# A message-passing layer on one core: sums of two neighbouring groups formed in halves of the TensorE array's columns, one-hot as the loaded operand, steps of four and three tiles

**Trace summary.** The page is one execution under the profiler, slowest core; times in us unless marked ns, Lnnn a source line. Parts: engine busy times, 40 slices in busy tenths (PEclk is TensorE's granted clock), DMA queues, the critical chain, the costliest instruction groups (busy, mean ns, idle before and its releaser), DMA issues.

```text
span 3558.2 us, 90188 instructions
## 1 busy us (share of the span) xinstructions
PE 3367.2 (95%) x22072; PEld 2940.6 (83%) x22072; DVE 2587.3 (73%) x6230; ACT 1749.9 (49%) x5837; POOL 2689.8 (76%) x2808
## 2 busy tenths in 40 slices
PE   7799999999999999999999999999999999999998
PEld 6788888888888888888888888888888888888887
DVE  8677777777777777777777777777777777777774
ACT  5355555544445444444444444444544444444443
POOL 8777777777777777777777777777777777777776
PEclk9999999999999999999999999999999999999997
DMA  9533333333333333333333333333333333333333
GB/s 281 115 110 105 105 105 108 107 101 101 98 104 99 100 101 100 104 98 100 101 99 102 99 100 100 98 105 99 101 99 101 103 98 100 100 100 105 101 100 100
DMA packets 269474, 378.34 MB, mean 106 GB/s; under 512 B 86612, under 2 KB 150789, under 8 KB 268310
## 3 DMA queue, kind: packets, MB, share of 16 engines
q0 software_dynamic: 89344, 180.86, 19.3%
q1 hardware_dynamic: 179622, 194.55, 17.7%
q10 hardware_dynamic: 464, 2.43, 0.4%
HBM read 360.48 MB, written 17.02 MB: 106 GB/s over the span
## 4 chain that ended last, share of the span: by engine, by line
PE 52%; POOL 20%; issue 13%; DMA 9%; ACT 3%; DVE 2%; POOLq 0%; ACTq 0%; DVEq 0%
PE ps L1119 23%; POOL gath L459 20%; PE ps L1103 11%; PE ps L1095 10%; DMA gath<-b_table,idx 9%; PE ps L1152 2%; PE ps L1109 2%; DVE gath L832 2%; ACT gath L564 1%; PE ps L1069 1%; ACT work L574 1%; PE ps L1110 1%; PE ps L1129 0%; PE ps L1159 0%; ACT idx L548 0%
## 5 line engine op out<-in xcount | busy, mean ns | idle before, releaser
L459 POOL DMA_INDIRECT gath<-b_table,idx x2736 | 2617.2, 957 | 839.3 <-issue 789.5
L1119 PE MATMUL ps<-h_tab,p_hot 128*128 128x480 f32 x6720 | 1685.6, 398 | 0.0
L1119 PEld LDWEIGHTS ps<-h_tab,p_hot 128*128 128x128 f32 x6720 | 1250.0, 194 | 178.7
L574 ACT ACTIVATE work<-ps,work 128x96 f32<-128x96 f32 x3360 | 848.7, 344 | 482.5 <-PE ps L1119 475.7
L564 ACT ACTIVATE gath<-gath 128x512 f32<-128x512 f32 x684 | 431.8, 631 | 1167.0 <-DVE gath L832 1164.6
L1103 PEld LDWEIGHTS ps<-onehot,gath 128*128 128x128 f32 x5472 | 685.0, 193 | 273.7 <-ACT gath L564 237.0
L832 DVE TENSOR_TENSOR gath<-ps,gath 128x512 f32<-128x512 f32 x684 | 473.1, 692 | 601.5 <-DMA gath<-b_table,idx 595.8
L1103 PE MATMUL ps<-onehot,gath 128*128 128x48 f32 x5472 | 740.3, 279 | 149.4 <-ACT gath L564 145.9
L1095 PE MATMUL ps<-rhs,lhs 96*128 96x128 f32 x5472 | 789.4, 289 | 12.8 <-DVE lhs L824 12.8
L1095 PEld LDWEIGHTS ps<-rhs,lhs 96*128 96x128 f32 x5472 | 685.6, 197 | 12.9 <-issue 12.9
L824 DVE TENSOR_SCALAR_CACHE_REDUCE lhs<-nodes 48x512 f32<-48x512 f32 x684 | 509.0, 744 | 35.4 <-issue 8.6
(11 more groups left out here) (106 smaller groups left out, 1612.6 us busy)
## 6 DMA issues: line engine op xcount, KB each, us to landing
nodes<-dst_row SPq DMA_DIRECT2D x782, 96.0 KB
lhs<-in_edge_t SPq DMA_DIRECT2D x684, 64.0 KB
gath<-b_table,idx POOLq DMA_INDIRECT x2736
work<-key_row SPq DMA_DIRECT2D x84, 256.0 KB, 3.6
rhs<-a_table SPq DMA_DIRECT2D x684, 24.0 KB
work<-in_edge_t SPq DMA_DIRECT2D x196, 32.0 KB
b_table<-nodes SPq DMA_DIRECT2D x7, 512.0 KB, 3.4
a_table<-nodes SPq DMA_DIRECT2D x7, 512.0 KB, 5.4
```

The lines of the kernel that those rows point to most:

```text
L459: pool.indirect_dma_start(gath[:, u, t, :], None, b_table, bass.IndirectOffsetOnAxis(ap=idx[:, u, t:t + 1], axis=0)).then_inc(gathered[u], 16)
L574: m = nc.scalar.activation(p_sel[:, t % 2, RUN_COLS * q + j, :], ps_run[:, r % 2, j * split:(j + 1) * split], ACT.Copy, scale=p_mask[:, RU ...
L1119: mm = nc.tensor.matmul(ps_run[:, r % 2, :].rearrange("p (j w) -> p j w", j=RUN_COLS), p_hot[:, t % 2, i, :], h_parts[:, first:first + BLO ...
```

**Starting point.**

| | before |
|---|---|
| median of 3 runs | 3554.46 us (3552.52 to 3558.19) |
| profiled execution, its time | 3560.11 us |
| profiled execution, its span | 3558.2 us |
| TensorE busy, matmul | 3367.2 us (95%) |
| TensorE busy, weight load | 2940.6 us (83%) |
| VectorE busy | 2587.3 us (73%) |
| ScalarE busy | 1749.9 us (49%) |
| GpSimd busy | 2689.8 us (76%) |
| mean granted TensorE clock, share of full | 0.976 |

**Task.**

```python
h = jnp.maximum(_layernorm(x, axis=-1), 0.0)
# the layer, with x = h
x_i = x[dst]
x_j = x[src]
tmp = jnp.concatenate([x_i, x_j, edge_attr], axis=1)
h = jax.nn.relu(tmp @ W1 + b1)
msg = h @ W2 + b2
out = jax.ops.segment_sum(msg, dst, num_segments=N_NODES)
# then the residual
x = x + out
```

**Modification.** The sums of two neighbouring gathered groups are now formed together. The one-hot (128 edges by 48 nodes) is the loaded operand and the rectified rows (128 edges by 128 hidden) are streamed, where before the rows were loaded and the one-hot was streamed. The first group of the pair writes PSUM partitions 0 to 47, the second 64 to 111, and the matmuls of the two alternate. ScalarE copies the result to SBUF (`keep_sums`), TensorE transposes it (`turn_sums`), and VectorE copies the transposed sums for `fold`. Steps hold four and three tiles in turn, so that a cycle has 28 gathered tiles and 4 picked ones; there are 96 cycles, 11 early groups and 14 lead tiles. In all 2,702 tiles are gathered (2,736 before) and 95 groups are picked by `run_p` (84 before). The sums of a pair come every second step, so the slots of two steps come free together. The fold and the addition to the output stand two steps later, and TensorE waits for that addition before it transposes.

```diff
-EARLY = 14
-EARLY_A = 36
-EARLY_B = 20
+EARLY = 11
+EARLY_A = 32
+EARLY_B = 12
 LEAD = 4
+STEP_TILES = (4, 3)
+TWO_STEPS = sum(STEP_TILES)
+LEAD_TILES = LEAD // 2 * TWO_STEPS
+GATHER_TILES = PERIOD // 2 * TWO_STEPS
+CYCLE_TILES = GATHER_TILES + TILES
+CYCLES = 96
+ALL_TILES = EARLY * TILES + LEAD_TILES + CYCLES * CYCLE_TILES - TILES
...
-        ps_sum = ps[:, 2, 0:2 * WIN]
-        ps_out = ps[0:feat, 3, 0:2 * WIN]
+        ps_sum = ps[:, 2, 0:hidden]
+        ps_sum_t = ps[:, 3, 0:P]
+        ps_out = ps[0:feat, 3, P:P + 2 * WIN]
...
+        def step_tiles(k):
+            return STEP_TILES[k % 2]
...
             # GpSimd, gather_group
-                for t in range(TILES):
+                for t in range(step_tiles(k)):
...
             # ScalarE
+            def keep_sums(k, it):
+                act.wait_ge(summed, it * PERIOD + k + 1)
+                nc.scalar.copy(sums_n, ps_sum[0:e_row + WIN, :]).then_inc(sums_kept, 1)
...
-                    if k >= SLOTS:
-                        take_idx(k, it)
...
+                    if j % 2 == 0:
+                        keep_sums(k - 3, it)
+                        take_idx(k, it)
+                        take_idx(k + 1, it)
...
             # VectorE
             def copy_sums(k, it):
-                dve.wait_ge(summed, it * PERIOD + k + 1)
-                nc.vector.tensor_copy(sums[:], ps_sum).then_inc(sums_copied, 1)
+                dve.wait_ge(sums_turned, it * (PERIOD // 2) + k // 2 + 1)
+                nc.vector.tensor_copy(sums, ps_sum_t.rearrange("p (h w) -> p h w", h=2)[:, :, 0:WIN]
+                                      ).then_inc(sums_copied, 1)
...
-                        add_out(k - 4, it, after, beside)
+                        add_out(k - 6, it, after, beside)
...
             # TensorE
             def make_z(k, it):
                 s, u = it * PERIOD + k, k % SLOTS
                 pe.wait_ge(hott_ready, s + 1)
-                for t in range(TILES):
+                if k >= 2:
+                    pe.wait_ge(z_added, s - 1)
+                for t in range(step_tiles(k)):
...
             def make_sums(k, it):
-                s, u = it * PERIOD + k, k % SLOTS
-                pe.wait_ge(r_ready, s + 1)
+                u = (k - 1) % SLOTS
+                pe.wait_ge(r_ready, it * PERIOD + k + 1)
                 for t in range(TILES):
-                    mm = nc.tensor.matmul(ps_sum[:, k % 2 * WIN:(k % 2 + 1) * WIN], gath[:, u, t, :], onehot[:, u, t, :],
-                                          start=(t == 0), stop=(t == TILES - 1))
-                mm.then_inc(summed, 1)
+                    for h in range(2):
+                        n = STEP_TILES[h]
+                        if t < n:
+                            mm = nc.tensor.matmul(ps_sum[h * e_row:h * e_row + WIN, :], onehot[:, u + h, t, :],
+                                                  gath[:, u + h, t, :], start=(t == 0), stop=(t == n - 1))
+                mm.then_inc(summed, 2)
+
+            def turn_sums(k, it):
+                pe.wait_ge(sums_kept, it * (PERIOD // 2) + k // 2 + 1)
+                nc.tensor.transpose(ps_sum_t[:, 0:e_row + WIN], sums_n, ident[0:e_row + WIN, 0:e_row + WIN]
+                                    ).then_inc(sums_turned, 1)
...
-                    make_sums(k - 3, it)
-                    if j == 3 and ends_e:
-                        make_sums_tail(place_e(c - 1, it))
+                    if j % 2 == 0:
+                        make_sums(k - 3, it)
...
                     if not final:
                         run_p(j, c, it)
-                    if j % 2 == 0:
-                        fold(k - 3, it)
+                    if j % 2:
...
+                        if k > 5:
+                            pe.wait_ge(out_added, it * PERIOD + k - 5)
...
+                    if j % 2:
+                        turn_sums(k - 4, it)
+                    if j % 2 == 0 and k >= 6:
+                        fold(k - 5, it)
```

More of the change, by code:

```diff
@@ L37, in gnn @@
     e_cols = TILES * P
-    groups = n_tiles // TILES
-    true_tiles = n_tiles - 3
+    cycles = CYCLES
+    groups = EARLY + LEAD + cycles * (PERIOD + 1) - 1
+    true_tiles = n_tiles - 1
     n_edges = true_tiles * P
-    cycles = (groups + 1 - EARLY - LEAD) // (PERIOD + 1)
     items = cycles - 1
@@ L66, in gnn @@
     assert chunks * chunk_tiles == node_tiles and chunk_tiles == 2 * units
-    assert groups * e_cols == edge_cols and EARLY + LEAD + cycles * (PERIOD + 1) == groups + 1 and cycles > EARLY + 5
+    assert n_tiles == ALL_TILES and cycles > EARLY + 5
     assert BLOCKS * PARTS >= node_tiles and RUN_COLS * split <= BANK and runs == PERIOD
@@ L151, in gnn @@
             "p (a t) -> p a t", a=5)
-        early_parts = [(early_a[:, t:t + 12, :], t, 12) for t in range(0, EARLY_A, 12)] + [
-            (early_b[:, t:t + 10, :], EARLY_A + t, 10) for t in range(0, EARLY_B, 10)]
+        early_parts = [(early_a[:, t:t + 8, :], t, 8) for t in range(0, EARLY_A, 8)] + [(early_b, EARLY_A, EARLY_B)]
+        spare = h_tmp[:].rearrange("p b j f -> p (b j f)")
+        b2_deg = spare[0:e_row + WIN, 0:4 * feat].rearrange("p (b f) -> p b f", b=4)
+        sums_n = spare[0:e_row + WIN, 4 * feat:4 * feat + hidden]
         p_dst_bc = nodes[e_row:e_row + WIN, 0:e_cols]
@@ L170, in gnn @@
         p_mask = part(PARTS * TILES).rearrange("p (j t) -> p j t", t=TILES)
+        sums = part(2 * WIN).rearrange("p (h w) -> p h w", h=2)
+        gen_msg = part(feat)
         p_key = part(e_cols)
@@ L251, in group_of, with within, tile_of, p_tile @@
             return EARLY + LEAD + k // PERIOD * (PERIOD + 1) + k % PERIOD + it * (PERIOD + 1)
+        def step_tiles(k):
+            return STEP_TILES[k % 2]
+        def within(k):
+            return k // 2 * TWO_STEPS + k % 2 * STEP_TILES[0]
+        def tile_of(k, it):
+            if k < LEAD:
+                return early_tiles + within(k)
+            k -= LEAD
+            return early_tiles + LEAD_TILES + k // PERIOD * CYCLE_TILES + within(k % PERIOD) + it * CYCLE_TILES
+        def p_tile(c, it):
+            return early_tiles + LEAD_TILES + GATHER_TILES + (c + it) * CYCLE_TILES
+        kinds = 8
+        def by_kind(rows):
+            a, b = early_tiles, early_tiles + LEAD_TILES
+            c = b + (cycles - 1) * CYCLE_TILES
+            first, n = STEP_TILES[0], CYCLE_TILES
+            early = rows[:, 0:a].rearrange("p (g t) -> p g t", t=TILES)
+            lead = rows[:, a:b].rearrange("p (j t) -> p j t", t=TWO_STEPS)
+            whole = rows[:, b:c].rearrange("p (c t) -> p c t", t=n)
+            steps = whole[:, :, 0:GATHER_TILES].rearrange("p c (j t) -> p c j t", t=TWO_STEPS)
+            last = rows[:, c:c + GATHER_TILES].rearrange("p (j t) -> p j t", t=TWO_STEPS)
+            return (early, lead[:, :, 0:first], lead[:, :, first:], steps[:, :, :, 0:first], steps[:, :, :, first:],
+                    whole[:, :, GATHER_TILES:], last[:, :, 0:first], last[:, :, first:])
+        def bases_by_kind(row):
+            a, b = EARLY, EARLY + LEAD
+            c = b + (cycles - 1) * (PERIOD + 1)
+            lead = row[:, a:b].rearrange("p (j h) -> p j h", h=2)
+            whole = row[:, b:c].rearrange("p (c g) -> p c g", g=PERIOD + 1)
+            steps = whole[:, :, 0:PERIOD].rearrange("p c (j h) -> p c j h", h=2)
+            last = row[:, c:groups].rearrange("p (j h) -> p j h", h=2)
+            return (row[:, 0:a], lead[:, :, 0], lead[:, :, 1], steps[:, :, :, 0], steps[:, :, :, 1], whole[:, :, PERIOD],
+                    last[:, :, 0], last[:, :, 1])
         def fills(k, it):
@@ L349, in store_front, with load_tail @@
                     sp.nop()
-            def load_tail(g, place, first=False):
+            def load_tail(g, tile, place, first=False):
                 if not first:
                     sp.wait_ge(p_z_ready, place)
-                sp.dma_start(p_dst_bc, dst_flat[:, ds(g * e_cols, e_cols)].partition_broadcast(WIN)).then_inc(p_dst_in, 16)
-                sp.dma_start(p_lhs[feat:e_row, :], edge_t[0:edge_feat // 2, ds(g * e_cols, e_cols)]).then_inc(p_loaded, 16)
-                sp.dma_start(p_lhs[e_row + WIN:P, :], edge_t[edge_feat // 2:edge_feat, ds(g * e_cols, e_cols)]
+                sp.dma_start(p_dst_bc, dst_flat[:, ds(tile * P, e_cols)].partition_broadcast(WIN)).then_inc(p_dst_in, 16)
+                sp.dma_start(p_lhs[feat:e_row, :], edge_t[0:edge_feat // 2, ds(tile * P, e_cols)]).then_inc(p_loaded, 16)
+                sp.dma_start(p_lhs[e_row + WIN:P, :], edge_t[edge_feat // 2:edge_feat, ds(tile * P, e_cols)]
                              ).then_inc(p_loaded, 16)
@@ L642, in _ @@
                 rectify(k - 3, 0)
+                if k % 2 == 0:
+                    keep_sums(k - 3, 0)
             act.wait_ge(flag_ready, 1)
@@ L734, in find_bases @@
                 dve.wait_ge(dst_in, 16)
-                firsts = dst_sb[0:1, :].rearrange("p (g t) -> p g t", t=TILES)[:, :, 0]
```

(122 more changed lines are left out.)

77 lines of the change are left out of this document (39 added, 38 removed).

**Estimate beforehand.** The prediction took GpSimd's gathers as the bound, TensorE just below: 96 cycles x 35.4 us + 128 us of start and end = 3526 us. It forecast 3525 us, range 3485 to 3665 us.

**Effect.** About level: a run takes 0.37% more time than it did.

| | before | after |
|---|---|---|
| median of 9 runs | 3556.55 us (3552.52 to 3560.64) | 3569.55 us (3566.42 to 3572.55) |
| profiled execution, time / span | 3560.11 / 3558.2 us | 3560.47 / 3558.6 us |
| TensorE busy, matmul / weight load | 3367.2 / 2940.6 us | 3403.5 / 2827.1 us |
| VectorE, ScalarE, GpSimd busy | 2587.3, 1749.9, 2689.8 us | 2800.3, 1955.4, 2667.9 us |
| mean granted TensorE clock | 0.976 | 0.993 |

The ratio is 1.0037, with a 95% interval of 1.0026 to 1.0047: the change makes the kernel slower by 0.37%, or 13 us, where 3525 us was forecast. The profiled execution of the changed kernel was some 9 us faster than its median, and that of the kernel before 4 us slower than its own, so that the two traces differ by only 0.4 us in span, where the times differ by 13 us.

A forecast was written before the change was run, and what follows sets the result against it.

The forecast's parts named there:

- the only slower way that was priced: Sums of a pair: halves run in turn, 1.7 us a pair; TensorE needs 37.1 us a cycle, near 3690 us; slower 0.35.
- GpSimd sets the pace in the steady stage: Steady stage: GpSimd's gathers (759.7 us) and gaps (241.8 us) fill 1000 us; TensorE is close behind, busy 953 us.
- The halves run side by side: Sums of a pair on TensorE: if halves overlap, about 0.96 us a pair, saving some 4.3 us a cycle.
- Slots freed two at a time cost GpSimd little: Slots after a pair's last gather: over 6 us to free, against 8.8 us of next gathers; about 2 us to spare.
- A gather costs 1.263 us, whatever runs beside it: GpSimd in each cycle: 28 gathers at the earlier mean of 1.263 us need 35.4 us.
- 96 cycles of 35.4 us and 128 us of start and end: Whole kernel: GpSimd's cycles plus start and end sum to 3526 us.
- TensorE needs 34.3 us in every cycle: TensorE per cycle: from 38.5 us, less four tiles of z and overlapped sums, plus transposes; just below GpSimd's 35.4 us.

**Why the prediction was wrong.**

**The main cause of the measured 13 us:** the split that the new sums allow took 32 gathers out of the cycles, worth 40 us at 1.25 us each, but put 11 more picked groups on VectorE and TensorE, and the work of these gave the gain back in two places. VectorE's additions of the picked parts, with both operands in SBUF, hold up the gathers that run beside them: with the second operand read from PSUM instead, at equal count and nearly equal length and with half of the parts left out of the sums, the changed kernel took 3505.88 us, 60 us less by the ratios to the kernel before, and the kernel before 24 us less, so that this cost grew by 36 us. And in the first 11 cycles, which carry an early group beside the picked one, TensorE needs more time than GpSimd's gathers: with 16 picking matmuls fewer in each of them the kernel took 23 us less. Less 40 us and 7 us for an earlier start, plus 36 and 23 us, makes 12 us more; 13 were measured. That these meet so closely is in part luck: each of the three reliefs is known to some 4 to 6 us, and 8 of the 23 us lie behind the early cycles in the trace. With both reliefs the kernel, which then leaves out parts of its sums, took 3482.99 us, 1.8% less than before.

The way was forecast wrong, faster for slower. That 3569.55 us lies within 3485 to 3665 us owes nothing to the mechanism that was forecast: the only slower way that was priced had the two halves run one after the other, and they ran side by side.

- **GpSimd sets the pace in the steady stage: right.** At most 9 us in 1000 are put down to a slot, before as after, in gaps no longer than the others. With the new sums alone and the old split, TensorE's busy time fell from 953 to 904 us in 1000 and the time did not fall (ratio 1.0012).
- **The halves run side by side: right.** The sums of seven tiles took 1.07 us, and 0.96 us was the estimate. The feared slower way, one half behind the other with 3690 us, did not come.
- **Slots freed two at a time cost GpSimd little: right.** In the late cycles of the trace no gather that begins a pair waited for a slot; the index copies that release it were done 3.6 us ahead in the mean, where about 2 us were forecast.
- **A gather costs 1.263 us, whatever runs beside it: the step that failed.** The forecast took the mean spacing of before as a constant of the gather, and so 35.4 us for 28 of them. That mean held two things: 1.25 us of an undisturbed gather, and hold-ups by VectorE that belong to the picked groups, not to the gathers. They went from 82 long gathers to 174, and a late cycle took 35.65 us; with the cause removed it took 34.99. The growth lies in picked-part additions that begin together with a gather, 139 cases against 26 after the first 600 us; with the new sums but the old split the long gathers were 90. The change moved work from what sets the pace to work that slows it down.
- **96 cycles of 35.4 us and 128 us of start and end: short by 32 us in the trace.** In the span of 3558.6 us the 85 cycles behind the first 11 took 22 us more than forecast, cycles 2 to 11 took 12 us more, and the rest 2 us less. There is a slip in the sum, too: 85 cycles of 40.4 us are 3434 us and not 3430, which leaves 124 us for start and end and makes the forecast 3522 us.
- **TensorE needs 34.3 us in every cycle: wrong for the first 11.** In the late stage it was busy 968.73 us in 1000, at 35.6 us a cycle 34.5. But an early cycle has a second tail (its z 0.89 us, its sums 0.82, its turn 0.48 and its fold 0.30 us in the trace: 2.5 us), and TensorE, without any idle time, took 36.6 us. Before, 39.6 to 39.9 us of such work lay just under the 40.0 us of 32 gathers, so the trace of before showed no loss there, and the forecast averaged the cycles and did not see that the limit would change hands in them. The trace of before did show how near the limit was: in this stretch of it TensorE was busy 498.87 us of 500 (times, then matmul, weight load, VectorE, ScalarE, GpSimd, clock, DMA share, GB/s).

```profile
150.00:650.00 500.00, 498.87 (x3509) 444.39 (x3508) 386.47 (x965) 272.82 (x893) 378.92 (x398) 1.00 0.37 106
```

By the Trainium skill, "SBUF — State Buffer", section Who interferes with whom, a VectorE instruction with two inputs in SBUF contends with a GpSimd instruction that reads SBUF, and one with at most one such input, outside the faster two-port modes, does not. The traces agree: with both operands in SBUF gathers took up to 1.43 us, with one in PSUM 0.945 us each. The same section of the Trainium skill tells of a probe in which a two-input addition did not stall a DMA, and infers that making descriptors needs only the write interface; the measurement differs for the indirect DMAs that GpSimd issues here, whose row numbers lie in SBUF (`idx`).

**What to carry to other kernels.**

Before taking a mean spacing as the price of an instruction, look at its distribution: here it was an undisturbed value with a tail of longer ones, the tail came from another engine, and it grew with that engine's work. Where one engine sets the pace and another is within a few per cent of it, compare the two in each kind of cycle, since the pace-setter can differ between them. And where GpSimd issues the DMAs that set the pace, the additions worth moving are those of VectorE with both operands in SBUF: one operand in PSUM was worth 60 us of 3564 here. That is the price of the hold-up and not yet a gain: the runs that show it leave half of the parts out, and no run shows what it costs to bring them to PSUM.

**What the runs showed of the hardware.**

An undisturbed indirect gather of 128 rows of 512 bytes takes 1.25 us from start to start (0.945 us busy, 0.305 us to issue the next). Whether VectorE's four additions, 1.64 us from the first one's start to the last one's end, lengthen it depends on where they fall. In the changed kernel, after the first 300 us, those that ended 0.9 to 1.1 us after the start of a gather cost it nothing, those that ended after 1.2 to 1.3 us cost it 0.15 us, and those after 1.5 to 1.6 us 0.44 us. Of the 32 that ended 0.6 to 0.9 us after its start 25 lengthened it, too, by 0.13 us in the mean of all 32, so that the end of the additions alone does not tell. Two matmuls with 48 loaded columns each, in the two halves of the array's columns, ran at once: they started 0.01 us apart, a pair every 0.11 us, and seven tiles took 1.07 us where the three tiles of z behind them took 0.87 us.
